# Hot rounds re-cut and re-ordered, setup moved between engines, and steps re-ordered late in a recommendation-model kernel on one core

## What was changed

The single-table rounds come first: three rounds of one table, then five of two, of which the last two have tables of 10 rows. ACT issues the first two rows of the first table (a quarter instead of a half) and then the ids for the gathers, which SP issued first until now. DVE's memset of `pairs` goes ahead of round 0; the memsets of `turned_hi`, `turned_lo` and `ones` go to POOL, ahead of the gathers. The second layer's bias is no longer split: one product with both operands in fp32 takes the place of two. The last hot fill is copied by DVE instead of ACT. The three banks after the hot rounds are taken in the order in which they come free. Sixteen warm-up transposes are left of 18. Late in the order of steps, batches (3,2) and (3,3) come ahead of `l2` of tile 1, and `gram` (3,3) ahead of `l2` of tile 2.

```diff
--- before.py
+++ after.py
@@ -29,8 +29,8 @@
 
 
 HP = 125
-ROUNDS = [[2], [3], [6, 7], [8, 19], [21, 23], [0, 4], [5, 12], [25]]
-NK = [8, 8, 8, 8, 8, 10, 10, 8]
+ROUNDS = [[2], [3], [6], [7, 8], [19, 21], [23, 25], [0, 4], [5, 12]]
+NK = [8, 8, 8, 8, 8, 8, 10, 10]
 NR = len(ROUNDS)
 WIDE = 2
 ONEHOT = [f for fs in ROUNDS for f in fs]
@@ -57,7 +57,7 @@
 
 FBANKS = 4
 
-WARM_UPS = 18
+WARM_UPS = 16
 
 
 SLOT_OF = [0] + [f + 1 for f in GATHERED] + [f + 1 for f in ONEHOT]
@@ -89,9 +89,9 @@
     out += hot(7) + batch(2, 0) + gram(0, 0, 1, 2, 3) + batch(2, 1)
     out += gram(1, 0) + batch(2, 2) + [("turn", 0)] + gram(1, 1) + [("l1", 0)] + gram(1, 2) + [("h1t", 0)]
     out += batch(2, 3) + gram(1, 3) + [("l2", 0)] + gram(2, 0) + [("turn", 1)] + batch(3, 0) + gram(2, 1)
-    out += [("l1", 1)] + gram(2, 2) + [("h1t", 1)] + batch(3, 1) + gram(2, 3) + [("l2", 1)] + batch(3, 2)
-    out += [("turn", 2)] + batch(3, 3) + gram(3, 0) + [("l1", 2)] + gram(3, 1) + [("h1t", 2)] + gram(3, 2)
-    out += [("l2", 2)] + gram(3, 3) + [("turn", 3), ("l1", 3), ("h1t", 3), ("l2", 3)]
+    out += [("l1", 1)] + gram(2, 2) + [("h1t", 1)] + batch(3, 1) + batch(3, 2) + gram(2, 3) + batch(3, 3)
+    out += [("l2", 1), ("turn", 2)] + gram(3, 0) + [("l1", 2)] + gram(3, 1) + [("h1t", 2)] + gram(3, 2, 3)
+    out += [("l2", 2), ("turn", 3), ("l1", 3), ("h1t", 3), ("l2", 3)]
     return out
 
 
@@ -108,10 +108,12 @@
                                + [("batch", t, i) for t in range(TILES) for i in range(NB)])
 LAST_FILL = [max(i for i, s in enumerate(FILLS) if s[0] != "batch" or s[1] == t) for t in range(TILES)]
 
-BY_DVE = [s[0] == "batch" and i > FILL_OF["fill", NH - 1] for i, s in enumerate(FILLS)]
+BY_DVE = [i >= FILL_OF["fill", NH - 1] for i in range(len(FILLS))]
 L2_BANK = FBANKS - 1
-BANK_OF = [i % FBANKS if i <= FILL_OF["fill", NH - 1] else (i - FILL_OF["fill", NH - 1]) % (FBANKS - 1)
-           for i in range(len(FILLS))]
+LAST_HOT = FILL_OF["fill", NH - 1]
+
+FREED = [b for b in [(LAST_HOT + 1 + k) % FBANKS for k in range(FBANKS)] if b != L2_BANK]
+BANK_OF = [i % FBANKS if i <= LAST_HOT else FREED[(i - LAST_HOT - 1) % len(FREED)] for i in range(len(FILLS))]
 
 FORMER = [max([j for j in range(i) if BANK_OF[j] == BANK_OF[i]], default=None) for i in range(len(FILLS))]
 LAST_IN_L2 = max(i for i in range(len(FILLS)) if BANK_OF[i] == L2_BANK)
@@ -165,9 +167,6 @@
         w2_sb = sb("w2_sb", [P, 4, HID2], F32)
         b2_sb = sb("b2_sb", [1, HID2], F32)
         ones = sb("ones", [1, P], F32)
-        ones_r = sb("ones_r", [1, P], F32R)
-        b2_hi = sb("b2_hi", [1, HID2], F32R)
-        b2_lo = sb("b2_lo", [1, HID2], F32R)
         w3_bc = sb("w3_bc", [P, HID2], F32)
         second = sb("second", [P, PAIR_COLS], I32)
 
@@ -194,7 +193,7 @@
         w3_landed = sem("w3_landed")
         b2_landed = sem("b2_landed")
         second_landed = sem("second_landed")
-        first_half_landed = sem("first_half_landed")
+        first_piece_landed = sem("first_piece_landed")
         table_landed = [sem(f"table_landed{i}") for i in range(TSLOTS)]
         bc_landed = [sem(f"bc_landed{i}") for i in range(TSLOTS)]
         batch_landed = [sem(f"batch_landed{i}") for i in range(GSLOTS)]
@@ -224,7 +223,6 @@
         w1_summed = sem("w1_summed")
         w1_hi_made = sem("w1_hi_made")
         w1_lo_made = sem("w1_lo_made")
-        b2_split = sem("b2_split")
         l1_made = sem("l1_made")
         h1_made = sem("h1_made")
         h1t_made = sem("h1t_made")
@@ -287,12 +285,11 @@
                     sp.wait_ge(tab_lo_made, piece(r - TSLOTS, 0) + NK[r - TSLOTS] // PIECE)
                 for k, f in enumerate(ROUNDS[r]):
                     src = tables[f].rearrange("(p k) d -> p (k d)", p=HP)
-                    first = NK[0] // 2 * D if r == 0 else 0
+                    first = PIECE * D if r == 0 else 0
                     for a, b in ((0, 112), (112, HP)):
                         sp.dma_start(tab_raw[a:b, slot, k, first:NK[r] * D], src[a:b, first:]) \
                             .then_inc(table_landed[slot], 16)
 
-            sp.dma_start(ids_sb[:], ins["ids"].rearrange("(q t) f -> q t f", t=TILES)).then_inc(ids_landed, 16)
             for r in range(NR):
                 load_tables(r)
                 if r == TSLOTS - 1:
@@ -321,6 +318,12 @@
             pool.wait_ge(ident_zeroed, 1)
             nc.gpsimd.affine_select(out=ident[:], in_=ident[:], compare_op=ALU.not_equal, fill=1.0, base=0,
                                     pattern=[[-1, P]], channel_multiplier=1).then_inc(ident_made, 1)
+            pool.wait_ge(ident_made, 1)
+            nc.gpsimd.memset(turned_hi[96:P, :, :, :].bitcast(F32), 1.0).then_inc(bias_rows_set, 1)
+            pool.wait_ge(bias_rows_set, 1)
+            nc.gpsimd.memset(turned_lo[96:P, :, :, :].bitcast(F32), 0.0).then_inc(bias_rows_set, 1)
+            nc.gpsimd.memset(ones[:], 1.0).then_inc(ones_set, 1)
+            pool.wait_ge(bias_rows_set, 2)
             pool.wait_ge(ids_landed, 16)
             for t in range(TILES):
                 for i in range(NB):
@@ -339,18 +342,18 @@
 
         @block.scalar
         def _(act):
-            half = NK[0] // 2 * D
             for a, b in ((0, 112), (112, HP)):
-                act.dma_start(tab_raw[a:b, 0, 0, 0:half],
-                              tables[ONEHOT[0]].rearrange("(p k) d -> p (k d)", p=HP)[a:b, 0:half]) \
-                    .then_inc(first_half_landed, 16)
+                act.dma_start(tab_raw[a:b, 0, 0, 0:PIECE * D],
+                              tables[ONEHOT[0]].rearrange("(p k) d -> p (k d)", p=HP)[a:b, 0:PIECE * D]) \
+                    .then_inc(first_piece_landed, 16)
+            act.dma_start(ids_sb[:], ins["ids"].rearrange("(q t) f -> q t f", t=TILES)).then_inc(ids_landed, 16)
 
             def split_piece(c):
 
                 r, i = PIECES[c]
                 if r == 0 and i == 0:
-                    act.wait_ge(first_half_landed, 32)
-                elif i == (NK[r] // PIECE // 2 if r == 0 else 0):
+                    act.wait_ge(first_piece_landed, 32)
+                elif i == (1 if r == 0 else 0):
                     act.wait_ge(table_landed[r % TSLOTS], TABLE_LANDS[r])
                 if c >= PSLOTS:
                     wait_piece_used(act, c - PSLOTS)
@@ -377,7 +380,8 @@
                         if piece(r, i) + PSLOTS < len(PIECES):
                             split_piece(piece(r, i) + PSLOTS)
                     for k in range(len(ROUNDS[r])):
-                        copy_fill(FILL_OF["fill", FIRST_OF[r] + k])
+                        if not BY_DVE[FILL_OF["fill", FIRST_OF[r] + k]]:
+                            copy_fill(FILL_OF["fill", FIRST_OF[r] + k])
                     if piece(r, NK[r] // PIECE - 1) + PSLOTS < len(PIECES):
                         split_piece(piece(r, NK[r] // PIECE - 1) + PSLOTS)
                     if r >= NR - THIRDS:
@@ -424,6 +428,7 @@
             nc.vector.tensor_copy(row_id8[:], row_id8_i[:]).then_inc(row_ids_cast, 1)
             nc.vector.tensor_copy(row_id10[:], row_id10_i[:]).then_inc(row_ids_cast, 1)
             nc.vector.memset(vec[:, :, :, VECS:QUAD], 0.0).then_inc(pads_zeroed, 1)
+            nc.vector.memset(pairs[:], 0.0).then_inc(pairs_zeroed, 1)
             dve.wait_ge(row_ids_cast, 2)
             for c, (r, i) in enumerate(PIECES):
                 row_id, n, slot = row_id8 if NK[r] == 8 else row_id10, len(ROUNDS[r]), r % TSLOTS
@@ -441,18 +446,10 @@
                                         tab_hi[0:HP, c % PSLOTS, 0:n, :].bitcast(F32), ALU.subtract) \
                     .then_inc(tab_lo_made, 1)
 
-            nc.vector.memset(pairs[:], 0.0).then_inc(pairs_zeroed, 1)
-            nc.vector.memset(turned_hi[96:P, :, :, :].bitcast(F32), 1.0).then_inc(bias_rows_set, 1)
-            nc.vector.memset(turned_lo[96:P, :, :, :].bitcast(F32), 0.0).then_inc(bias_rows_set, 1)
-            nc.vector.memset(ones[:], 1.0).then_inc(ones_set, 1)
+            dve.wait_ge(fill_made, LAST_HOT + 1)
+            fill_copy(nc.vector.tensor_copy, FILLS[LAST_HOT], BANK_OF[LAST_HOT]).then_inc(fill_copied_dve, 1)
             dve.wait_ge(dense_w1_landed, 32)
             nc.vector.tensor_tensor(w1_dense[:], w1_dense[:], w1_second[:], ALU.add).then_inc(w1_summed, 1)
-            dve.wait_ge(ones_set, 1)
-            dve.wait_ge(b2_landed, 16)
-            nc.vector.tensor_copy(ones_r[:], ones[:]).then_inc(b2_split, 1)
-            nc.vector.tensor_copy(b2_hi[:], b2_sb[:]).then_inc(b2_split, 1)
-            dve.wait_ge(b2_split, 2)
-            nc.vector.tensor_tensor(b2_lo[:], b2_sb[:], b2_hi[:].bitcast(F32), ALU.subtract).then_inc(b2_split, 1)
             for k in range(THIRDS):
                 dve.wait_ge(w1_hi_made, k + 1)
                 nc.vector.tensor_tensor(w1_lo[:, k, :], w1_raw[:, k, :], w1_hi[:, k, :].bitcast(F32),
@@ -598,13 +595,13 @@
                 elif kind == "l2":
                     t = step[1]
                     if t == 0:
```

(6 more changed lines are left out.)

## The program it belongs to

```python
e = jnp.stack([tbl_0[ids[:, 0]], tbl_1[ids[:, 1]], ..., tbl_25[ids[:, 25]]], axis=1)
all_vecs = jnp.concatenate([r_dense_proj[:, None, :], e], axis=1)
interactions = jnp.einsum('bnd,bmd->bnm', all_vecs, all_vecs)
rows, cols = np.triu_indices(27, k=1)
z = jnp.concatenate([r_dense_proj, interactions[:, rows, cols]], axis=1)
h = jnp.concatenate([z, r_dense_proj], axis=1)
h = jnp.maximum(h @ W_top1 + b_top1, 0.0)
h = jnp.maximum(h @ W_top2 + b_top2, 0.0)
y = h @ W_top3
```

## Baseline

| | us |
|---|---|
| median of 3 runs | 124.81 |
| lowest and highest run | 123.38, 124.87 |
| profiled execution | 124.13 |
| its span, first to last instruction | 122.3 |
| PE busy in it | 105.3 |
| DVE, POOL, ACT busy | 81.5, 57.2, 48.9 |
| bytes moved | 16.49 MB |

### Its profile

One profiled execution on the slowest core, in us unless ns is written; L12 is line 12 of the kernel. 1 busy time (PEld: TensorE's weight loads), 2 busy tenths in 40 slices (PEclk: granted clock), 3 DMA queues, 4 the chain that ended last, 5 costly groups with the idle time before them and its releaser, 6 DMA issues.

```text
span 122.3 us, 3385 instructions
## 1 busy us (share of the span) xinstructions
PE 105.3 (86%) x1434; PEld 82.0 (67%) x1434; DVE 81.5 (67%) x156; ACT 48.9 (40%) x89; POOL 57.2 (47%) x60
## 2 busy tenths in 40 slices
PE   4778936999999999999999762999999986994972
PEld 4645515788888888888888452777886875773560
DVE  4599939969899999999996797550641363005101
ACT  3225216227959378269429450132220510221130
POOL 2488888788883887606774819760620000000000
PEclk9999995589999999999999999599999999999999
DMA  3999999999999999999920210221010000000000
GB/s 81 258 265 260 259 289 255 249 261 255 259 243 225 262 236 231 257 297 243 279 76 21 56 35 21 48 48 27 24 48 5 5 0 5 0 5 0 0 0 1
DMA packets 6956, 16.49 MB, mean 135 GB/s; under 512 B 1927, under 2 KB 2568, under 8 KB 6942
## 3 DMA queue, kind: packets, MB, share of 16 engines
q1 hardware_dynamic: 5124, 12.61, 41.2%
q0 software_dynamic: 1664, 3.41, 11.5%
q10 hardware_dynamic: 154, 0.26, 0.6%
HBM read 16.27 MB, written 0.00 MB: 133 GB/s over the span
## 4 chain that ended last, share of the span: by engine, by line
PE 69%; DMA 9%; DVE 7%; ACT 5%; SPq 4%; issue 3%; DVEq 0%
PE fill_ps L523 17%; PE fill_ps L525 17%; DMA tab_raw<-in_tbl 9%; PE gram_ps L558 9%; PE fill_ps L610 6%; PE fill_ps L544 5%; PE l_ps L581 3%; SPq L292 3%; PE l_ps L588 2%; PE l_ps L584 2%; PE l_ps L585 2%; PE turn_ps L596 2%; ACT vec L240 2%; DVE w_lo L458 2%; PE turn_ps L568 1%
## 5 line engine op out<-in xcount | busy, mean ns | idle before, releaser
L335 POOL DMA_INDIRECT gathered<-in_tbl,ids_sb x52 | 56.4, 1084 | 31.4 <-issue 12.2
L523 PE MATMUL fill_ps<-hot,tab_hi 125*128 125x512 f32 x112 | 46.7, 417 | 5.2 <-DVE tab_lo L439 5.2
L525 PE MATMUL fill_ps<-hot,tab_lo 125*128 125x512 f32 x112 | 45.3, 405 | 0.0
L436 DVE TENSOR_SCALAR hot<-ids_bc,row_id 125x1024 fp32r<-125x1024 int32 (+1 forms) x68 | 42.1, 660 | 3.4 <-PE fill_ps L525 1.9
L523 PEld LDWEIGHTS fill_ps<-hot,tab_hi 125*128 125x128 f32 x112 | 22.1, 197 | 13.2 <-issue 7.2
L358 ACT CAST tab_hi<-tab_raw 125x512 fp32r<-125x512 f32 (+1 forms) x34 | 18.7, 558 | 28.0 <-DMA tab_raw<-in_tbl 16.6
L525 PEld LDWEIGHTS fill_ps<-hot,tab_lo 125*128 125x128 f32 x112 | 22.1, 197 | 4.2
L439 DVE TENSOR_TENSOR tab_lo<-tab_raw,tab_hi 125x512 fp32r<-125x512 f32 (+1 forms) x34 | 20.0, 588 | 3.9 <-ACT tab_hi L358 3.7
L558 PE MATMUL gram_ps<-vec 128*32 128x27 f32 x1024 | 13.0, 200 | 4.1 <-DVE pairs L472 2.5
L558 PEld LDWEIGHTS gram_ps<-vec 128*32 128x32 f32 x1024 | 11.2, 115 | 7.8 <-issue 5.0
L472 DVE COPY_PREDICATED pairs<-second,gram_ps 128x104 f32<-128x104 int32 x16 | 4.2, 269 | 17.2 <-ACT pairs L397 17.2
(11 more groups left out here) (48 smaller groups left out, 66.7 us busy)
## 6 DMA issues: line engine op xcount, KB each, us to landing
tab_raw<-in_tbl SPq DMA_DIRECT2D x8, 448.0 KB
ids_bc<-in_ids_hot SPq DMA_DIRECT2D x5, 512.0 KB, 12.0
tab_raw<-in_tbl SPq DMA_DIRECT2D x4, 560.0 KB
gathered<-in_tbl,ids_sb POOLq DMA_INDIRECT x52, 7.5
ids_bc<-in_ids_hot SPq DMA_DIRECT2D x3, 256.0 KB, 5.7
w_raw<-in_w_pairs SPq DMA_DIRECT2D x3, 256.0 KB, 17.9
w_sb<-in_W_top SPq DMA_DIRECT2D x1, 512.0 KB, 15.6
tab_raw<-in_tbl SPq DMA_DIRECT2D x8, 52.0 KB
```

What stands on the lines that cost most here:

```text
L335: pool.indirect_dma_start(out=gathered[:, n % GSLOTS, j, :], out_offset=None, in_=tables[f], in_offset=bass.IndirectOffsetOnAxis(ap=ids_sb ...
L436: nc.vector.tensor_scalar(hot[0:HP, (PIECE * c + k) % HOTS, 0:n, :], ids_bc[0:HP, slot, 0:n, :], row_id[0:HP, j:j + 1], None, ALU.is_equal ...
L523: nc.tensor.matmul(into, tab_hi[0:HP, c % PSLOTS, f, k * D:(k + 1) * D], one_hot, start=first, stop=False)
L525: used = nc.tensor.matmul(into, tab_lo[0:HP, c % PSLOTS, f, k * D:(k + 1) * D], one_hot, start=False, stop=last)
```

## Measured

Run time went down by 5.8%.

The changed kernel takes 117.74 us (median; 116.5 to 118.69) against 124.84 for the kernel before, run beside it: a ratio of 0.942, 95% interval 0.931 to 0.954. The profiled execution took 116.5 us with a span of 114.7, against 124.13 and 122.3. Executions of one kernel differ here, those of the kernel before from 122.9 to 130.9 us over all that were run, and a ratio with an interval leaves out runs that took over 1.5% longer than the fastest of their kernel.

What follows compares the result with a forecast made beforehand. Transfers at 249 KB/us were taken to bound the hot rounds, then PE's holes and the ACT and VectorE chain. Span 122.3 + 0.3 - 2.7 = 119.9, plus 1.83 outside it: 121.7 us; range 119.2 to 124.0.

Steps and rivals of the forecast that it cites:

- The head: Start of the kernel: first hot matmul perhaps 0.6 us sooner, ids landing about 1 us later, worth nothing at the end.
- Three single rounds, and the large last round: Hot rounds: 3.1 us hole before round 3, round 7 landing at 59.8 us, last hot matmul at 71.8, +1.8 us.
- the half clock in round 3: Hole before round 3: clock likely falls as before, adding 2.1 to 2.9 us to when PE is ready for round 7.
- the forecast's own chain: Round 7: from landing, two hi pieces and ACT's first copy (1.0 us) to PE's start at 62.3, then 9.2 of matmuls.
- the prediction's own sign of being wrong: End of the hot rounds: a last hot matmul before 70 us would mean bytes are not the bound.
- rival B: Hot rounds: transfers don't bind, round 7 has landed when PE wants it; 120.1 us, at best 117.2; chance 0.14.
- VectorE after the last round: Last hot matmul to gram (0,2): copy 0.7 us, then sum, w1_lo, batch copy; restart at 75.8 against 75.51, +0.3 us.
- The tail: Late steps: waits before gram (3,0) and turn 3 go, -1.25 and -1.6 us, bias exchange +0.15; sum -2.7 us.
- The clock: Hole before gram (0,2), about 2.1 us: the clock was taken to fall as before.
- A: After the last hot round: the clock doesn't fall in the hole, 120.0 us; chance 0.22.
- C: New hole before round 7: the clock falls there, costing 1.7 us (123.4 us) or 2.9 (124.6 us); chance 0.22.

## Looking back

### Why the prediction was wrong

**The head: the step that failed.** "All this is worth nothing at the end, since the bytes set when later rounds land." The bytes do, at a rate, and I took the rate of before, 249 KB/us, for a property of the chip. It went with the order at the head of SP's queue. Moving the ids away from it alone is worth 3.4 us at the last hot matmul in the kernel before, where the prediction has nothing, and the two kernels lie 3.55 apart; in the changed kernel, whose new cut needs the rows earlier, it is worth some 4 us or more (72.6 and 74.3 with the ids first, half clock for 3.4 us in round 7 included; 66.3 to 68.7 without). Why the place matters stays open. The same step had the ids land about 1 us later; they landed 4 later (gathers from 8.34 instead of 4.35). And the first matmul came later, 7.10 us, not 0.6 sooner. The rule weighed there (Trainium skill, DMA: Bandwidth & Descriptors, "Issuing engines are not separate DMA queues": another issuer saves issue time only) agrees with the runs: on SP's queue behind table 0 the ids cost no more than on ACT's, 0.949 and 0.954 of before.

**Three single rounds, and the large last round: right in their mechanism, wrong in their landings.** Where the ids stand first, the hole of 3 us (4.10 measured), the late round 7 (63.0) and PE's wait for ACT's copies (2.00) all come as described, in the new cut alone. In the changed kernel the rows land at 20.5 and 54.8 us, both holes close, and the half clock in round 3 (2.1 to 2.9 us of the forecast) doesn't come: 1.00 from 3 to 26 us. With the landing that was measured, the forecast's own chain gives 54.8 + 1.14 + 1.0 = 56.9 for PE's start and 9.2 more: 66.1, where 66.4 was measured. But PE had no idle before 56.98, so it was no longer waiting for the transfers: that is the prediction's own sign of being wrong, a last hot matmul before 70 us. Two slips of the sums are small: round 3 has 4088 KB of SP's queue ahead of it, not 4097, and the chain gives 62.3 + 0.1 + 9.2 = 71.6 for the last hot matmul, as rival B has it, not the 71.8 that was carried on.

**VectorE after the last round: right.** 4.0 us forecast, 4.23 measured. The rest is the copy: it took 1.04 us, beyond the upper bound of 1.02 and not the 0.7 that I took, and the sum behind it began 0.89 us after it did. What the prediction didn't ask is whether that gain lasts: from the last hot matmul to turn 0 it takes 9.7 to 10.2 us in the five profiles of the old setup (median 10.1), 8.9 to 10.5 in ten of the new (median 9.3), so of the 1.3 us won at the restart about 0.7 remains; the changed kernel's first profile has the shortest of all.

**The tail: right.** From PE's restart to the end -2.7 was forecast and measured, and the experiment with the old order brings both waits back. The match to a tenth is in part luck: in the second profile of the changed kernel, at half clock for longer, that stretch took 46.1 us, 0.7 less than before. From the first `l2` to the end, where no profile is at half clock, it is 2.9 in every pair of an old and a new kernel.

**The clock.** It fell after the last round, as forecast; the windows after (the third number from the end is the granted clock):

```profile
71.00:74.40 3.40, 3.17 (x155) 2.65 (x146) 1.41 (x4) 0.51 (x2) 2.52 (x3) 0.55 0.23 63
74.40:76.00 1.60, 1.52 (x73) 1.31 (x75) 1.20 (x4) 0.48 (x2) 1.00 (x2) 1.00 0.19 56
```

**The rivals.** B is the nearest: transfers didn't bind round 7, and its 120.1 us (at best 117.2) hold the result between them. At best it had the hot rounds end at 70.0 - 2.9 = 67.1, with the clock up in round 3, and 66.4 was measured. But it holds only with the faster stream, which B didn't have either; with the old head the transfers do bind round 7. A is weaker than thought: in the kernel before with the ids on ACT the clock stayed up after the hot rounds, and from the last hot matmul to the end it took 52.2 us, against 52.4 with the half clock before. C needed a hole before round 7 that wasn't there; in the changed kernel with the ids first and with the gathers held, which have it (2.24 and 2.19 us), the clock did fall behind it, for 3.4 us; in the kernel before with the new cut (2.00 us) it didn't. The range was too narrow at its lower end because I gave the rate no bounds. Even the 262 GB/s of two windows of before, which are 256 KB/us, would have put round 7 at 26.65 + (13900 - 5804) / 256 = 58.3 us and the sum at 120.2; that a whole stretch can move at 278 no window that I had read showed.

### What to carry to other kernels

A transfer rate read from a saturated stream can hang on the order of the transfers: give it bounds from the trace's own stretches, and count a transfer that leaves the head of the busiest queue among the changes that can move every landing behind it. Before a landing is put on the path, look whether the engine that is to be fed was idle for it. When many edits come together, test the smallest one at the very start alone; here one moved line carried about half of the gain. Before a wait is taken away from a run of short matmuls, look whether the same trace shows idle that nothing explains right behind it.

### What the hardware showed that was not expected

- The place of 52 KB in 128 rows goes with how fast the stream moves with full engines: 241 to 264 GB/s from 3 to 26 us in the six profiles where they head SP's queue, 266 to 284 in the nine where they stand elsewhere and nothing is put in their place (table above). Why isn't shown.
- A transfer on ACT's queue can come late beside SP's stream: the ids, issued right behind table 0's first rows, let the gathers begin at 8.34 us instead of 4.35 (behind table 0 on SP's queue, at 8.09); table 0's first 125 KB on ACT's queue were ready for ACT at 6.02 us, in the kernel before 250 KB at 4.51, and the same 250 KB at 6.13 with the ids moved to ACT.
- A hole doesn't by itself bring the clock down. The kernel before with the ids on ACT had the same hole of 2.56 us after the hot rounds as the earlier trace rows, and its granted clock was 1.00 from 66 to 80 us (9.04 us of PE work in them):

```profile
66.00:80.00 14.00, 9.04 (x408) 6.98 (x407) 9.14 (x22) 3.45 (x9) 8.06 (x8) 1.00 0.17 41
```

- VectorE's copy of a fill (512 columns from PSUM) took 1.04 us, its copy of a batch of the same size 0.70.
